# Expert rounds: two shared steps moved behind the sorted steps, the slot inversion done in three steps, and a gather wait for each buffer

**Profiler page.** One profiled execution on the slowest core, in us unless ns is written; L12 is line 12 of the kernel. 1 busy time (PEld: TensorE's weight loads), 2 busy tenths in 40 slices (PEclk: granted clock), 3 DMA queues, 4 the chain that ended last, 5 costly groups with the idle time before them and its releaser, 6 DMA issues.

```text
span 1965.8 us, 31803 instructions
## 1 busy us (share of the span) xinstructions
PE 1747.9 (89%) x11154; PEld 1543.5 (79%) x11154; DVE 1392.4 (71%) x2536; ACT 1026.4 (52%) x2052; POOL 783.0 (40%) x860
## 2 busy tenths in 40 slices
PE   5999999999999999999969999999289984999990
PEld 4788888888888878888858788888166784999990
DVE  4665465465445788777758887777699897788876
ACT  4344344334322434555546446554488653888882
POOL 2132232232222101777731037777222041788840
PEclk9899999999998999999978999999699986999995
DMA  4200000000012430666753326666710013788948
GB/s 161 65 1 12 11 0 11 11 11 0 11 58 65 129 126 20 205 198 193 204 185 118 116 63 208 191 197 172 232 65 1 1 63 139 255 268 271 275 166 267
DMA packets 147128, 233.00 MB, mean 119 GB/s; under 512 B 28226, under 2 KB 103236, under 8 KB 142020
## 3 DMA queue, kind: packets, MB, share of 16 engines
q1 hardware_dynamic: 123396, 167.04, 26.2%
q0 software_dynamic: 23616, 64.52, 11.1%
HBM read 175.65 MB, written 55.33 MB: 117 GB/s over the span
## 4 chain that ended last, share of the span: by engine, by line
PE 62%; issue 13%; DVE 13%; POOL 6%; ACT 3%; DMA 2%; SPq 0%; POOLq 0%; DVEq 0%; ACTq 0%
PE bank L172 42%; PE bank L2179 4%; PE bank L1310 3%; PE bank L432 2%; PE bank L450 1%; POOL a_aTm L920 1%; PE bank L1319 1%; POOL d_got L2571 1%; POOL a_xa L905 1%; PE bank L2618 1%; PE bank L1230 1%; POOL a_rs L164 1%; DVE d_back L2768 1%; PE bank L239 1%; PE bank L475 1%
## 5 line engine op out<-in xcount | busy, mean ns | idle before, releaser
L1865 POOL DMA_INDIRECT got<-b_rows,b_gather_i x168 | 170.5, 1015 | 215.5 <-PE bank L1310 164.9
L183 POOL TENSOR_TENSOR spare_g<-neg_half 128x1 f32<-128x1 f32 x80 | 20.9, 262 | 579.1 <-ACT a_sg L563 142.5
L172 PE MATMUL bank<-gT_hi,w_hi 128*128 128x512 f32 x592 | 246.5, 416 | 0.8 <-DVE gT_lo L1651 0.8
L172 PE MATMUL bank<-gT_hi,w_lo 128*128 128x512 f32 x592 | 237.1, 401 | 0.0
L172 PE MATMUL bank<-gT_lo,w_hi 128*128 128x512 f32 x592 | 236.9, 400 | 0.0
L1651 DVE TENSOR_TENSOR gT_lo<-bank,gT_hi 128x512 fp32r<-128x512 f32 x148 | 97.3, 690 | 134.2 <-ACT gT_hi L1453 106.2
L1483 ACT ACTIVATE m_hi<-gs 128x512 fp32r<-128x512 f32 x116 | 73.0, 633 | 121.8 <-DVE gs L1658 67.5
L172 PE MATMUL bank<-w_hi,m_hi 128*128 128x256 f32 x464 | 130.7, 282 | 5.2 <-DVE sent L1680 5.2
L172 PEld LDWEIGHTS bank<-gT_hi,w_lo 128*128 128x128 f32 x592 | 113.1, 191 | 27.9
L172 PEld LDWEIGHTS bank<-gT_hi,w_hi 128*128 128x128 f32 x592 | 113.8, 192 | 22.0 <-DVE gT_lo L1651 0.9
L172 PEld LDWEIGHTS bank<-gT_lo,w_hi 128*128 128x128 f32 x592 | 114.1, 193 | 21.5
(11 more groups left out here) (465 smaller groups left out, 5650.9 us busy)
## 6 DMA issues: line engine op xcount, KB each, us to landing
v_raw<-in_units SPq DMA_DIRECT2D x39, 1024.0 KB, 5.0
w_raw<-in_units SPq DMA_DIRECT2D x56, 256.0 KB, 3.8
shared<-in_units SPq DMA_DIRECT2D x40, 256.0 KB, 4.1
b_rows<-x SPq DMA_DIRECT2D x16, 512.0 KB, 3.1
got<-b_rows SPq DMA_DIRECT2D x16, 512.0 KB, 4.5
d_back<-d_kept SPq DMA_DIRECT2D x16, 512.0 KB, 8.9
close_back<-b_kept SPq DMA_DIRECT2D x14, 512.0 KB, 8.8
w_raw<-b_folded SPq DMA_DIRECT2D x26, 256.0 KB, 4.3
```

The source lines that it names most:

```text
L172: ins = pe.matmul(out, a, b, start=first and n == 0, stop=last and n == of - 1)
L1865: g.indirect_dma_start(b.got[:, kg % 4, c, :], None, dram.rows[rnd], bass.IndirectOffsetOnAxis(b.gather_i[:, q:q + 1], 0)).then_inc(r.gath ...
```

**Old kernel.**

| what | value |
|---|---|
| median of 3 runs | 1962.32 us (1961.79 to 1965.76) |
| the profiled execution: its own time | 1967.77 us |
| the profiled execution: span of the profile | 1965.8 us |
| TensorE busy | 1747.9 us, 89% |
| VectorE busy | 1392.4 us, 71% |
| ScalarE busy | 1026.4 us, 52% |
| GpSimd busy | 783.0 us, 40% |
| chain that ended last, share by engine | PE 62%, issue 13%, DVE 13%, POOL 6%, ACT 3%, DMA 2% |
| TensorE busy in 780 to 940 us (sort steps of the first round) | 160.0 of 160 us |
| TensorE busy in 940 to 1020 us (end of the first round) | 63.42 of 80 us, granted clock 0.89 |
| TensorE busy in 1340 to 1420 us (end of the second round) | 47.98 of 80 us, granted clock 0.81 |

**Computes.**

```python
for j in range(C):                                   # two rounds
    residual = xf                                    # 4096 x 256
    gate = xf @ router_W[j] + router_b[j]
    _, ids = top_k(gate + gate_bias[j], 2)
    sel = (ids[:, :, None] == arange(E)).any(axis=1)
    weights = softmax(where(sel, gate, -inf))
    h = einsum('nh,ehi->eni', xf, exp_Wup) + exp_bup
    h = silu(einsum('eni,eij->enj', h, exp_Wg) + exp_bg) * h
    eo = einsum('eni,eih->enh', h, exp_Wdown) + exp_bdown
    combined = einsum('ne,enh->nh', weights, eo)
    s = (xf @ share_Wup + share_bup).reshape(-1, 2, 256)
    s = silu(s @ share_Wg + share_bg) * s
    share_out = (s @ share_Wdown + share_bdown).sum(axis=1)
    y = residual + combined + share_out
    xf = y * rsqrt(mean(y * y) + eps) * norm_w[j]
```

**Patch.**

`LATE` goes from 1 to 2, so two old steps stand behind the 21 sort steps and six in front; the late tiles get fixed `got` buffers (`row_slot`), and their reload waits for the last gather block in that buffer. The four quarters of the inversion are put into three groups, `((0,), (1,), (2, 3))`: the third iteration does two quarters, for which a second set of one-hot tables is made one iteration ahead, in memory that `p_hT` and `shared` have at other times. The first four gathers of a round wait for the last old step in their own buffer, and no longer for the last old step in front.

```diff
-LATE = 1
+LATE = 2
 FRONT_STEPS, LATE_LOAD = 2 * NB - LATE, 2 + NBB
+HOT_GROUPS = ((0,), (1,), (2, 3))
 def row_slot(t, rnd):
-    return t % 4 if t < NB - LATE else (rnd * NBB + NBB + t - (NB - LATE)) % 4
+    return t % 4 if t < NB - LATE else NB - 1 - t
+def last_in_slot(slot, rnd):
+    return max(kg for kg in range(rnd * NBB, (rnd + 1) * NBB) if kg % 4 == slot)
...
     for t in range(NB - LATE, NB):
-        sp.wait_ge(r.gT_ps.sem, r.gT_ps.at(first_sort(rnd * NBB + NBB - 4 + t - (NB - LATE))))
+        sp.wait_ge(r.gT_ps.sem, r.gT_ps.at(first_sort(last_in_slot(row_slot(t, rnd), rnd))))
...
-    def inverse(j):
-        ...
-        for col in range(COLS // 4):
-            ins = pe.matmul(B[6][:, 0:2 * NQB], b.hot_in[...], b.hot_id[...], start=col == 0, stop=col == COLS // 4 - 1)
+    def inverse(group):
+        for side, j in enumerate(HOT_GROUPS[group]):
+            ...
+            last = side == len(HOT_GROUPS[group]) - 1
+            for col in range(COLS // 4):
+                ins = pe.matmul(B[6][:, 0:2 * NQB], b.hot_ins[side][...], b.hot_ids[side][...],
+                                start=side == 0 and col == 0, stop=last and col == COLS // 4 - 1)
         ins.then_inc(r.inverse.sem, 1)
...
-        if INVERT_AT < j < INVERT_AT + 4:
-            hot_part(j - INVERT_AT)
+        if INVERT_AT < j < INVERT_AT + len(HOT_GROUPS):
+            for side in range(2):
+                hot_part(j - INVERT_AT, side)
...
-        if INVERT_AT <= j < INVERT_AT + 4:
+        if INVERT_AT <= j < INVERT_AT + len(HOT_GROUPS):
             inverted_vector(v, b, link, r, rnd, j - INVERT_AT)
-            if j < INVERT_AT + 3:
-                hot_vector(v, b, r, rnd, j - INVERT_AT + 1)
-        if j == INVERT_AT + 3:
-            index_vector(v, b, link, r)
+            if j + 1 < INVERT_AT + len(HOT_GROUPS):
+                for side in range(2):
+                    hot_vector(v, b, r, rnd, j - INVERT_AT + 1, side)
+            else:
+                index_vector(v, b, link, r)
...
         if k >= 4:
             g.wait_ge(r.gT_ps.sem, r.gT_ps.at(first_sort(kg - 4)))
         else:
-            g.wait_ge(r.gT_ps.sem, r.gT_ps.at(rnd * STEPS + FRONT_STEPS - 1))
+            g.wait_ge(r.gT_ps.sem, r.gT_ps.at(rnd * STEPS + NB + max(t for t in range(NB - LATE) if t % 4 == kg % 4)))
```

More of the change, by code:

```diff
@@ L1136, in b_sync @@
         for t in range(BACKS):
+            if t == 1 and LATE > 2:
+                sp.wait_ge(r.gT_ps.sem, r.gT_ps.at(STEPS - LATE))
             if t == BACKS - 1:
@@ L1362, in counts @@
         pe.matmul(B[6][:, E0 * NT:2 * E0 * NT], b.every, flat_picked, start=True, stop=True).then_inc(r.counted.sem, 1)
-    def inverse(j):
-        pe.wait_ge(r.hot_in.sem, r.hot_in.at(4 * rnd + j))
-        pe.wait_ge(r.hot_turn.sem, r.hot_turn.at(4 * rnd + j))
-        pe.wait_ge(r.hot_part.sem, r.hot_part.at(4 * rnd + j))
-        for col in range(COLS // 4):
-            run, at = col // HOT_RUN, col % HOT_RUN
-            ins = pe.matmul(B[6][:, 0:2 * NQB], b.hot_in[:, run, :, at], b.hot_id[:, run, :, :, at].rearrange("p a q -> p (a q)"), start=col == 0, stop=col == COLS // 4 - 1)
+    def inverse(group):
+        for side, j in enumerate(HOT_GROUPS[group]):
+            pe.wait_ge(r.hot_in.sem, r.hot_in.at(4 * rnd + j))
+            pe.wait_ge(r.hot_turn.sem, r.hot_turn.at(4 * rnd + j))
+            pe.wait_ge(r.hot_part.sem, r.hot_part.at(4 * rnd + j))
+            last = side == len(HOT_GROUPS[group]) - 1
+            for col in range(COLS // 4):
+                run, at = col // HOT_RUN, col % HOT_RUN
+                ins = pe.matmul(B[6][:, 0:2 * NQB], b.hot_ins[side][:, run, :, at], b.hot_ids[side][:, run, :, :, at].rearrange("p a q -> p (a q)"),
+                                start=side == 0 and col == 0, stop=last and col == COLS // 4 - 1)
         ins.then_inc(r.inverse.sem, 1)
@@ L1404, in b_tensor @@
                 pe.wait_ge(r.ranked.sem, r.ranked.at(rnd))
-            if INVERT_AT < j <= INVERT_AT + 4:
-                pe.wait_ge(r.inverted.sem, r.inverted.at(4 * rnd + j - INVERT_AT - 1))
+            if INVERT_AT < j <= INVERT_AT + len(HOT_GROUPS):
+                pe.wait_ge(r.inverted.sem, r.inverted.at(len(HOT_GROUPS) * rnd + j - INVERT_AT - 1))
             turn(third)
@@ L1483, in rounded_product, with hot_part @@
             act.activation(b.m_hi[st.par][:, o, :], b.gs[:, o, :], ACT.Copy).then_inc(r.m_hi.sem, 1)
-    def hot_part(j):
-        act.wait_ge(r.hot_at.sem, r.hot_at.at(4 * rnd + j))
-        act.activation(b.hot_id[:, :, 1], b.hot_at, ACT.Copy, scale=b.disp[:, DISP["p1"]]).then_inc(r.hot_part.sem, 1)
+    def hot_part(group, side):
+        if side < len(HOT_GROUPS[group]):
+            act.wait_ge(r.hot_at.sem, r.hot_at.at(4 * rnd + HOT_GROUPS[group][side]))
+            act.activation(b.hot_ids[side][:, :, 1], b.hot_ats[side], ACT.Copy, scale=b.disp[:, DISP["p1"]]).then_inc(r.hot_part.sem, 1)
     for j, now, after, third in turn_steps(rnd):
@@ L1521, in b_scalar @@
         if j == INVERT_AT:
-            hot_part(0)
+            hot_part(0, 0)
         if after is not None:
@@ L1716, in b_vector @@
             places_vector(v, b, link, r)
-            hot_vector(v, b, r, rnd, 0)
+            hot_vector(v, b, r, rnd, 0, 0)
         if rnd == 0:
@@ L1821, in places_vector, with hot_vector @@
     v.wait_ge(link.sem, link.next())
-def hot_vector(v, b, r, rnd, j):
+def hot_vector(v, b, r, rnd, group, side):
+    if side == len(HOT_GROUPS[group]):
+        return
+    j = HOT_GROUPS[group][side]
     cs = slice(j * COLS // 4, (j + 1) * COLS // 4)
[L1826 to L1829, removed]
+    if group:
+        v.wait_ge(r.inverse.sem, r.inverse.at(len(HOT_GROUPS) * rnd + group - 1))
+    v.tensor_tensor(b.hot_ats[side], hot_numbers(b.iotaq_h[:, 0:NQB, :]), hot_cols(b.at_h[:, cs], NQB), ALU.is_equal).then_inc(r.hot_at.sem, 1)
+    v.tensor_tensor(b.hot_ins[side], hot_numbers(b.iota_h), hot_cols(b.in_h[:, cs], P), ALU.is_equal).then_inc(r.hot_in.sem, 1)
     v.wait_ge(r.hot_at.sem, r.hot_at.at(4 * rnd + j))
-    v.tensor_tensor(b.hot_id[:, :, 0], b.hot_at, hot_cols(b.turn_h[:, cs], NQB), ALU.mult).then_inc(r.hot_turn.sem, 1)
+    v.tensor_tensor(b.hot_ids[side][:, :, 0], b.hot_ats[side], hot_cols(b.turn_h[:, cs], NQB), ALU.mult).then_inc(r.hot_turn.sem, 1)
 def inverted_vector(v, b, link, r, rnd, j):
-    v.wait_ge(r.inverse.sem, r.inverse.at(4 * rnd + j))
+    v.wait_ge(r.inverse.sem, r.inverse.at(len(HOT_GROUPS) * rnd + j))
     got = b.bank[6][:, 0:2 * NQB]
@@ L1839, in inverted_vector @@
     else:
-        v.wait_ge(r.inverted.sem, r.inverted.at(4 * rnd + j - 1))
+        v.wait_ge(r.inverted.sem, r.inverted.at(len(HOT_GROUPS) * rnd + j - 1))
         v.tensor_tensor(b.found, b.found, got, ALU.add).then_inc(r.inverted.sem, 1)
-    v.wait_ge(r.inverted.sem, r.inverted.at(4 * rnd + j))
+    v.wait_ge(r.inverted.sem, r.inverted.at(len(HOT_GROUPS) * rnd + j))
 def index_vector(v, b, link, r):
@@ L2899, in program @@
             b.gT_hi, b.gT_lo = ([sb(sc, f"{n}{i}", [P, KD, BS], F32R) for i in range(2)] for n in ("gT_hi", "gT_lo"))
-            b.p_hT = sb(sc, "p_hT", [P, KD, TB])
+            with ExitStack() as turned:
+                b.p_hT = sb(turned, "p_hT", [P, KD, TB])
+            hot_in_more = sb(sc, "b_hot_in_more", [P, HOT_RUNS, P, HOT_RUN], BF16)
             b.bias_cols = sb(sc, "bias_cols", [P, U0, 2 * KD])
@@ L2914, in program @@
             hot_buffers(sc, "b", NQB, HOT_RUNS)
-            b.shared = sb(sc, "shared", [P, NB, KD, TB])
+            with ExitStack() as kept:
+                b.shared = sb(kept, "shared", [P, NB, KD, TB])
+            hot_at_more, hot_id_more = sb(sc, "b_hot_at_more", [P, HOT_RUNS, NQB, HOT_RUN], BF16), sb(sc, "b_hot_id_more", [P, HOT_RUNS, 2, NQB, HOT_RUN], BF16)
+            b.hot_ins, b.hot_ats, b.hot_ids = (b.hot_in, hot_in_more), (b.hot_at, hot_at_more), (b.hot_id, hot_id_more)
             b.sent += [b.shared[:, i, :, :].rearrange("p k n -> p (k n)").rearrange("p (c n) -> p c n", c=QB) for i in range(SENDS - 2)]
@@ L2969, in program @@
                        picked=(1, 2), counted=(1, 2), ranked=(1, 2), expert=(1, 2), hot_at=(1, 8), hot_in=(1, 8), hot_turn=(1, 8), hot_part=(1, 8),
-                       inverse=(1, 8), inverted=(1, 8), gather_at=(1, 2), scatter_at=(1, 2), weighed=(CT, 2 * NB), mixed=(CT, 2 * NB), added=(1, 2 * (NB + CT - 1)), ss=(CT, 2 * NB),
+                       inverse=(1, 2 * len(HOT_GROUPS)), inverted=(1, 2 * len(HOT_GROUPS)), gather_at=(1, 2), scatter_at=(1, 2), weighed=(CT, 2 * NB), mixed=(CT, 2 * NB), added=(1, 2 * (NB + CT - 1)), ss=(CT, 2 * NB),
                        x=(1, NB))
```

**Effect.** The kernel now needs 0.55% less time.

The changed kernel took 1955.25 us (median of 9 runs), the kernel before 1967.01 us (median of 9 runs, the first three among them): a ratio of 0.9945, 95% interval 0.9935 to 0.9956, so 0.55% faster, some 11 us (8.7 to 12.8). The profiled spans differ as much: 1954.8 against 1965.8 us.

The account below looks back on a forecast made before the run. The prediction took TensorE as the bound inside the sorted steps, with gains only at the round ends: 4.5 us and about 3.5 us, a sum of 8 us. It forecast 1954 us, between 1947 and 1961.

Parts of the forecast that it names:

- the first seam: End of round one, where TensorE idles: the mix's four chunks end near 1008.2 instead of 1012.7 us, winning 4.5 us.
- inside the sorted steps: Within each round's sorted steps: TensorE is busy throughout and its work stays the same, so nothing is won.
- The first gather: GpSimd's gathering in round one: starts near 764.5 us instead of 775.8 us, about 11 us earlier.
- the last result: Last sorted block's result in round one: stands near 988 us, about 10 us before the last scatter's start at 997.8.
- only part of the earlier result would be kept: First round's end: little of the 10 us is kept, as VectorE works in order; mix starts near 1004.7, not 1007.4.
- the second seam: End of round two: first tile's fetch moves ahead, matrices and next tile still wait for the last shared step; 3.5 us.
- the wait for each buffer: GpSimd's first gathers: with the inversion one iteration sooner, it lets them start about 11 us earlier.
- The way to the other side: Doubled tables make TensorE wait some 2 us each round, earlier fetch gains nothing: about 1966 us; within 0.2% 0.17, slower 0.09.
- The sum of 8 us: Whole kernel: 4.5 us at the first round's end plus about 3.5 us at the second's.

**Why the prediction was right, and which terms were mis-sized.**

**The cause.** The gain is the place of the last sorted block. At the end of each round (the seam) its result has to be scattered to DRAM, fetched back and mixed, that is weighed and added by VectorE, before TensorE can go on. With one shared step more behind it, its result stands earlier (987.6 us, before 997.6 us; 1.7 of these 10 us stood ahead of the rounds already and are no gain), and its scatter and the fetch of the rows run while TensorE still has two shared steps to do. With the changed kernel's number of late steps set back to one and all else kept, the time was that of before (1965.96 against 1966.16 us). With two late steps but the inversion in four iterations and the gather wait of before, TensorE waited 6.8 and 6.7 us for gathered rows in the two rounds and the kernel was 5.5 us slower than before. So the change needs both parts, and the gain belongs to the late steps, which the earlier inversion makes affordable. How much of it is the scatter's wait: in the kernel before, with the last scatter alone no longer waiting for the last block, the time fell by 4.7 us (2.9 to 6.7). Of the rest of the 11 us, 2.0 us go in the profile with an earlier end of the last shared step at the first seam; what is left stays open.

**What held.** That nothing is won inside the sorted steps: through most of the round the blocks' results follow each other by 9.3 us, before and after. The first gather was forecast near 764.5 us and starts at 764.05; the last result was forecast near 988 us and stands at 987.6. These matches flatter the forecast, since the run stood 1.7 us earlier ahead of the rounds: counted from the round's block count, both come some 1.3 us later than forecast. That only part of the earlier result would be kept, because VectorE works in order and must add the last shared step and round two weights before it can mix, holds as well: the mix now starts at 1000.96 us with no idle time before it, right behind the weight rounding. The forecast was faster, 1954 us; measured were 1955.25 us.

**Mis-sized: the first seam, forecast 4.5 us, measured 6.4.** The forecast let the last shared step end where it ended before (1003.4 us). It ended 3.7 us earlier, 2.0 of them beyond the run's own shift. With the 4.0 us by which the seam shrank when the last scatter alone no longer waited, and 0.3 us for which one chunk of the mix still waited there, this makes up the 6.4 but for 0.1. The last shared step's down product on TensorE (start, duration, instruction, idle before it and its releaser) began in the kernel before with

```profile
997.70 0.36 PE L172 MATMUL bank<-w_hi,m_hi 128*128 128x256 f32 x1 [2.58 <-DVE sent L1680]
```

and after with

```profile
995.58 0.35 PE L173 MATMUL bank<-w_hi,m_hi 128*128 128x256 f32 x1 [1.49 <-DVE x L1691]
```

The same waits over both seams (who waited for whom: total, times, longest), before:

```profile
PE bank L172 <- DVE sent L1680: 5.2, 2, 2.6
```

and after:

```profile
PE bank L173 <- DVE x L1691: 3.0, 2, 1.5
```

Before, the step ahead was a sorted one, and VectorE rounded a weight for 0.7 us just ahead of that step's result; now the step ahead is a shared one, without that rounding and with four more matmuls on TensorE, those of the bias. So the product begins only 0.4 us earlier beyond the shift, though the wait is 1.1 us shorter. The larger part is its length: before, the granted clock in it was 0.67 and it took 5.1 us; after, it was 1.00 and it took 3.6 us. In the kernel before whose last scatter no longer waits it keeps 0.67 and 5.1 us, so the scatter isn't what lowers it. Over both seams, the three kernels that have one late step show the wait of 2.6 us and a slowed last product in five of six cases (0.67 to 0.71; at the second seam of the kernel before it ran at 1.00), the three with two late steps show 1.5 us and a slowed product in none of six. The shorter wait and the full clock thus go together, but that the one brings the other is not shown. The Trainium skill's page "TensorE: Matmul & The Clock Gate", in Part 1, calls the throttled clock the default that activity releases. Five of the six longer waits, with a slowed product behind them, agree; the sixth says that the wait alone doesn't decide it.

**Mis-sized: the second seam, forecast 3.5 us, measured 4.7.** The forecast put the issue of the layer's matrices and of the next tile's transfer on the last shared step, before as after. Before, that was not what held it: SyncE's queue (start, duration, instruction) stood until the last scatter had landed at 1385.99 us, 2.1 us after the last shared result stood (1383.89 us), and sent the first tile's fetch and then the layer's constants and matrices only from there on:

```profile
1386.05 1.91 SPq L1185 DMA_DIRECT2D close_back<-b_kept  x4
...
1388.52 0.50 SPq L1927 DMA_DIRECT2D heads<-in_consts  x1
```

After, the fetch is out early, and the constants and matrices follow as soon as the last shared result stands, at 1375.32 us:

```profile
1370.06 1.90 SPq L1193 DMA_DIRECT2D close_back<-b_kept  x4
...
1375.34 0.35 SPq L1944 DMA_DIRECT2D heads<-in_consts  x1
```

So the next tile's transfer is issued 5.2 us earlier beyond the shift of 8.2 us, and takes 8.35 us where it had taken 9.59: 6.4 us at its landing. Of these, 4.7 us are left at the first denominator of the next layer's attention, as the way from the landing to there takes 45.3 us after and 43.5 before; why was not tried. The clock of the last shared product has no part in this gain, as it was 1.00 here in both kernels.

**Not foreseen: 1.7 us given back.** In the second layer, preparing the last experts took 49.7 us, before 48.0. There the granted clock fell. The windows (stretch, its length, busy time of PE, PEld, DVE, ACT and POOL with instructions, granted clock, DMA share, GB/s) of the kernel before:

```profile
1624.60:1629.60 5.00, 5.00 (x48) 5.00 (x46) 0.94 (x4) 2.67 (x6) 0.00 (x0) 1.00 0.56 195
```

and of the kernel after, at the same distance from the stage's start:

```profile
1612.00:1617.00 5.00, 5.00 (x36) 5.00 (x34) 0.00 (x0) 2.78 (x6) 0.00 (x0) 0.72 0.41 137
```

All three kernels with two late steps show 49.6 or 49.7 us here and a clock of 0.71 or 0.72 in these 5 us, all three with one late step show 48.0 us and 1.00. Why is open; nothing in this stage was changed, and it was not tried.

**Wrong in the reasons: the wait for each buffer.** The forecast put the early start down to the inversion and to the finer wait together. With the common wait put back alone, the first gather started at 763.84 us and the time was 1955.88 us: the finer wait contributes nothing, since the last front step's transposes end as the row indices appear.

**The way to the other side**, in which the doubled tables hold TensorE up by 2 us in each round and nothing is won, did not come. Ahead of the doubled group of inversion matmuls TensorE waits 0.4 us in each round, for the rounded input of the next step and not for the tables, and both seams gain.

The sum of 8 us thus fell short of the 11 measured, of which 9.4 go with the change by the profiles. That 1954 and 1955.25 us lie so close is luck in part: the forecast started from the first three runs of the kernel before (1962.32 us), while the median of all nine is 1967.01 us, and this offset of 4.7 us hid the 3.8 us of gain, by the medians, that the sum missed.

**What to carry to other kernels.**

Work that nobody waits for belongs behind the step whose result has to travel (scatter, fetch, normalise), as much of it as the travel needs; look for it among steps that are free to move. Moving the needed step forward also moves the time by which its inputs must stand: check that side first, since here the same reordering without the earlier inversion lost 5.5 us. And measure how much of the earlier arrival the next engine's program order lets through: 8.2 us of earlier result in each round, counted without the shift that stood before, became 6.4 and 4.7 us of time.

**What the runs showed of the hardware.**

At the first seam a wait of 2.6 us before the last product went along with a granted clock of 0.67 in it, a wait of 1.5 us with 1.00: the same 28 matmuls took 5.1 and 3.6 us. One of six such waits of 2.6 us left the clock at 1.00. An indirect DMA of 128 rows costs GpSimd 0.94 to 1.4 us and 0.30 us of issue behind it, so the eight of a block take about 10.6 us, longer than TensorE's 9.3 us for a block; yet the rounds did not run at GpSimd's pace, because the last six blocks have scatters alone and it catches up: in the kernel before it waits 4.5 us for the last block's result.
